# Every fourth tile takes two neighbour rows from a one-hot matmul and 23 from gathers; the order of three other pieces is moved

## The diff under test

Of every four tiles, the third (tile mod 4 = 2) takes two neighbour rows through TensorE and 23 through gathers; the letters D (gathers) and d (one-hot side, one step later) mark its steps, 32 tiles in all. For such a tile, VectorE makes a second one-hot matrix, TensorE one more transpose of a broadcast key and 16 more matmuls, and ScalarE copies 512 columns instead of 256. VectorE's wait for that copy moves ahead of the maxima of rows 16 and on. The loops over pairs of steps become loops over four. Apart from this, ScalarE's sign of the next adjacency tile moves from the start of the step to behind the first probability chunk and the s2 copy, with the squares and TensorE's transposes moved accordingly; in SyncE's program the copies into the first table move ahead of step 0's other transfers; and the scratch area for indirect DMA descriptors is set to 8192 bytes of a partition (the default is 16384).

```diff
--- before.py
+++ after.py
@@ -66,29 +66,31 @@
 PHASES = [
     (0, 2, "nbvpf", "nbvpfgl"),
-    (2, 4, "nbvpfguh", "nbvpfguhs"),
-    (4, 16, "nbvpfguhs", "nbvpfguhs"),
+    (2, 4, "nbvpfguhD", "nbvpfguhsd"),
+    (4, 16, "nbvpfguhs", "nbvpfguhs", "nbvpfguhsD", "nbvpfguhsd"),
     (16, 18, "nbvpguhs", "nbvpguhsol"),
-    (18, 20, "nbvpgusocaL", "nbvpgusoam"),
-    (20, 32, "nbvpgusoamr", "nbvpgusoamr"),
+    (18, 20, "nbvpgusocaLD", "nbvpgusoamd"),
+    (20, 32, "nbvpgusoamr", "nbvpgusoamr", "nbvpgusoamrD", "nbvpgusoamrd"),
     (32, 34, "nbvpgusoamr", "nbvpgusoamrl"),
 ]
 GRAPH_FIRST, GRAPH_LOOPS = 34, 4
 GRAPH_PHASES = [
-    (0, 2, "nbvpgusocamrL", "nbvpgusoamr"),
-    (2, 14, "nbvpgusoamr", "nbvpgusoamr"),
+    (0, 2, "nbvpgusocamrLD", "nbvpgusoamrd"),
+    (2, 14, "nbvpgusoamr", "nbvpgusoamr", "nbvpgusoamrD", "nbvpgusoamrd"),
     (14, 16, "nbvpgusoamr", "nbvpgusoamrl"),
 ]
 LAST_PHASES = [
...
     (130, 132, "socamret", "oamret"),
@@ -100,14 +102,14 @@
 def run_phases(eng, body, phases, base=0):
-    for first, end, even, odd in phases:
-        if end - first == 2:
-            body(base + first, 0, even)
-            body(base + (first + 1), 1, odd)
+    for first, end, *steps in phases:
+        if end - first == len(steps):
+            for i, stages in enumerate(steps):
+                body(base + (first + i), i % 2, stages)
             continue
-        with eng.Fori(0, (end - first) // 2) as pair:
-            body(pair * 2 + (base + first), 0, even)
-            body(pair * 2 + (base + (first + 1)), 1, odd)
+        with eng.Fori(0, (end - first) // len(steps)) as round_:
+            for i, stages in enumerate(steps):
+                body(round_ * len(steps) + (base + (first + i)), i % 2, stages)
 def run_steps(eng, body):
@@ -138,6 +140,13 @@
 def in_slot(tile, slot):
     return (tile - slot) // 2 + 1
+def gathers(tile, slot):
+    if slot == 1:
+        return in_slot(tile, 1) * GATHERED
+    return tile // 4 * (2 * GATHERED - 1) + tile % 4 // 2 * (GATHERED - 1) + GATHERED
 def graph_layers(nc, x, adj, w0, b0, w1, a1, out):
@@ -215,7 +224,7 @@
-        last_key = sb("last_key", [P, 2])
+        last_keys = sb("last_keys", [P, 2, 2])
@@ -245,6 +254,7 @@
+        one_hot2 = sb("one_hot2", [P, TILES_PER_GRAPH, P])
@@ -267,7 +277,8 @@
         z_ps = ps("z_ps", [P, NODES])
         pt_other = byte_ps.rearrange("p (a b) -> p a b", b=P)
         pt_flat = pt_ps[:].rearrange("p a b -> p (a b)")
-        row_ps, pick_ps = pt_flat[:, 0:CH], pt_flat[:, CH:CH + P]
+        row_ps, row2_ps = pt_flat[:, 0:CH], pt_flat[:, CH:2 * CH]
+        pick_ps, pick2_ps = pt_flat[:, CH:CH + P], pt_flat[:, CH + P:CH + 2 * P]
         weights_loaded, x_first_loaded = sem("weights_loaded"), [sem(f"x_first_loaded{i}") for i in range(3)]
         pool_made, dve_consts_made = sem("pool_made"), sem("dve_consts_made")
@@ -283,6 +294,7 @@
+        second_hot_made = sem("second_hot_made")
@@ -336,6 +348,8 @@
             def step(k, slot, stages):
                 nrm, upd, mask, mul = k + NORM_LEAD, k - UPDATE_LAG, k - MASK_LAG, k - MULTIPLY_LAG
+                if at(k, 0):
+                    first_transfers()
                 if at(k, 1):
                     graph_stored(0)
                     for q in range(4):
@@ -371,8 +385,6 @@
                     wait(sp, result_made, mul - 1)
                     wait(sp, x1_stored[1 - slot], in_slot(mul, 1 - slot) * 16)
                     sp.dma_start(x1_att[:, 1 - slot, :], tile_rows(x1_rows, mul)).then_inc(x1_att_loaded[1 - slot], 16)
-                if at(k, 0):
-                    first_transfers()
                 if at(k, 1):
                     second_transfers()
                 elif "l" in stages:
@@ -445,7 +457,7 @@
                             pool.wait_ge(stored, NORM_LEAD // 2 * 16)
                     wait(pool, agg_made, k - 1)
                     hold(pool, picks_made, k + 1)
-                    for i in range(GATHERED):
+                    for i in range(GATHERED - 1 if "D" in stages else GATHERED):
                         pool.indirect_dma_start(
                             out=rows[:, slot, i * CH:(i + 1) * CH], out_offset=None,
                             in_=first_table if "f" in stages else table,
@@ -552,7 +564,6 @@
                 def last_maximum():
-                    dve.wait_ge(row_copied, upd + 1)
                     after(written[1])
                     folded = done(dve.tensor_tensor(agg[:], halves[1], rows[:, slot, (PICKS - 1) * CH:PICKS * CH], ALU.max))
                     after(folded)
@@ -565,6 +576,10 @@
                     dve.tensor_tensor(one_hot[:], pick_ps.unsqueeze(1).broadcast_to(wide),
                                       source_key[:].unsqueeze(2).broadcast_to(wide),
                                       ALU.is_equal).then_inc(one_hot_made, 1)
+                    if "d" in stages:
+                        dve.tensor_tensor(one_hot2[:], pick2_ps.unsqueeze(1).broadcast_to(wide),
+                                          source_key[:].unsqueeze(2).broadcast_to(wide),
+                                          ALU.is_equal).then_inc(second_hot_made, 1)
                 def group_round(part):
@@ -601,7 +616,7 @@
                 def name_picks():
-                    dve.tensor_copy(last_key[:, slot:slot + 1], top_keys[:, GATHERED:PICKS])
+                    dve.tensor_copy(last_keys[:, slot, :], top_keys[:, PICKS - 2:PICKS])
                     dve.tensor_scalar(picks[:, slot, :], top_keys[:, 0:PICKS], -1.0,
                                       table_base[:, bass.ds(k // TILES_PER_GRAPH, 1)], ALU.mult,
                                       ALU.add).then_inc(picks_made, 1)
@@ -674,7 +689,7 @@
                     hold(dve, s2_made, split + 1)
                     dve.tensor_tensor(s2_rest[:], s2_ps, s2_parts[:, split_cols], ALU.subtract).then_inc(rest_made, 1)
                 if "u" in stages:
-                    dve.wait_ge(rows_loaded[slot], in_slot(upd, slot) * (GATHERED * 16))
+                    dve.wait_ge(rows_loaded[slot], gathers(upd, slot) * 16)
                     wait(dve, ha_ps_made, upd)
                     wait(dve, rest_made, upd)
                 if "p" in stages and not at(k, 0):
@@ -692,6 +707,7 @@
                     after(grouped)
                     grouped = group_round(2)
                 if "u" in stages:
+                    dve.wait_ge(row_copied, upd + 1)
                     maximum(range(16, PICKS - 1))
                     last_maximum()
                 if "s" in stages:
@@ -846,27 +862,28 @@
                         wait(act, att_made, mul)
                     act.activation(prob_t[:, q, :, :], chunk_ps, ACT.Copy).then_inc(pt_made, 1)
-                if "b" in stages:
-                    make_sign(k + 2)
                 if "m" in stages:
                     copy_chunk(0)
-                if "b" in stages:
-                    square_half(k + 2, 0)
                 if "s" in stages:
                     hold(act, rest_made, split + 1)
                     middle = slice(PART_ROWS[1], P)
                     act.activation(s2_parts[middle, bass.ds(split % (2 * TILES_PER_GRAPH) * P, P)],
                                    s2_rest[middle, :], ACT.Copy).then_inc(middle_made, 1)
+                if "b" in stages:
+                    make_sign(k + 2)
                 if "a" in stages and "c" not in stages:
                     relu()
                 if "m" in stages:
                     copy_chunk(1)
                 if "b" in stages:
-                    square_half(k + 2, 1)
+                    square_half(k + 2, 0)
                 if "c" in stages and "t" in stages:
                     relu()
                 if "m" in stages:
                     copy_chunk(2)
+                if "b" in stages:
+                    square_half(k + 2, 1)
+                if "m" in stages:
                     copy_chunk(3)
                 if "c" in stages and "t" not in stages:
                     relu()
@@ -886,7 +903,8 @@
                     act.dma_start(tile_rows(x1_rows, upd), x1[:, slot, :]).then_inc(x1_stored[slot], 16)
                 if "g" in stages:
                     hold(act, row_ps_made, k)
-                    act.activation(rows[:, 1 - slot, GATHERED * CH:PICKS * CH], row_ps, ACT.Copy).then_inc(row_copied, 1)
+                    first, made_ps = (PICKS - 2, pt_flat) if "d" in stages else (PICKS - 1, row_ps)
+                    act.activation(rows[:, 1 - slot, first * CH:PICKS * CH], made_ps, ACT.Copy).then_inc(row_copied, 1)
                 if "u" in stages:
                     act.wait_ge(h2_ps_made, upd + 1)
                     wait(act, wh_ps_made, upd)
@@ -988,8 +1006,6 @@
                         pe.wait_ge(row_copied, k - 1)
                     pe.wait_ge(prob_made, mul + 1)
                     transpose_chunk(0)
-                if "b" in stages:
-                    transpose_half(k + 2, 0)
```

(31 more changed lines are left out.)

## The program it belongs to

```
h = relu(layernorm(x))
scores = where(adj != 0, -arange(2048), -inf)
vals, idx = top_k(scores, 25)
feats = where(vals > -inf, h[idx], -inf)          # 25 rows of 256 for each node
agg = feats.max(axis=2)
agg = where(degree <= 25, maximum(agg, 0), agg)
x = x + relu(concat([h, agg]) @ W0 + b0)
# second layer: wh = relu(layernorm(x)) @ W1; x = x + softmax(mask(leaky_relu(s1 + s2.T))) @ wh
```

## Where the time went without the edit

| | |
|---|---|
| median of 3 runs | 4090.09 us (4089.39 to 4091.35) |
| profiled execution | 4089.43 us, span 4087.3 us |
| busy: TensorE matmul (PE), weight load (PEld) | 3307.7 us (81%), 2606.7 us (64%) |
| busy: VectorE (DVE), ScalarE (ACT), GpSimd (POOL) | 3304.6 us (81%), 1914.8 us (47%), 2922.3 us (71%) |
| indirect gathers (L449) | 2688 from table, 384 from first_table |
| granted TensorE clock, mean | 0.924 |

### Its profile

One profiled execution on the slowest core, in us unless ns is written; L12 is line 12 of the kernel. 1 busy time (PEld: TensorE's weight loads), 2 busy tenths in 40 slices (PEclk: granted clock), 3 DMA queues, 4 the chain that ended last, 5 costly groups with the idle time before them and its releaser, 6 DMA issues. The chain is left out here.

```text
span 4087.3 us, 67140 instructions
## 1 busy us (share of the span) xinstructions
PE 3307.7 (81%) x18323; PEld 2606.7 (64%) x18436; DVE 3304.6 (81%) x10200; ACT 1914.8 (47%) x2544; POOL 2922.3 (71%) x3105
## 2 busy tenths in 40 slices
PE   3565578888888888888888888888888888888889
PEld 2444456666666666666676666766666666666667
DVE  6877788878888889888888888888888888887755
ACT  3222235454554545545455444554454554445356
POOL 5777777777777777777777777777777777777700
PEclk9767689999999999999999999999999999999999
DMA  7545666667666776667766676666766667666533
GB/s 253 172 155 160 176 211 206 206 198 219 219 205 204 198 229 213 206 205 196 230 212 205 204 196 231 212 205 201 226 206 211 204 198 215 198 201 186 162 112 110
DMA packets 331379, 812.55 MB, mean 199 GB/s; under 512 B 67940, under 2 KB 199783, under 8 KB 298215
## 3 DMA queue, kind: packets, MB, share of 16 engines
q0 software_dynamic: 147456, 402.85, 35.1%
q1 hardware_dynamic: 131078, 359.98, 24.9%
q10 hardware_dynamic: 52704, 48.00, 3.5%
HBM read 756.02 MB, written 54.53 MB: 198 GB/s over the span
## 5 line engine op out<-in xcount | busy, mean ns | idle before, releaser
L449 POOL DMA_INDIRECT rows<-table,picks x2688 | 2549.8, 949 | 818.9 <-issue 817.6
L1037 PE MATMUL pt_ps<-gather_h,one_hot 128*128 128x256 f32 x4096 | 960.9, 395 | 38.5 <-DVE one_hot L565 38.4
L962 PE MATMUL att_ps<-wh,prob_t 128*128 128x257 f32 (+1 forms) x4096 | 983.0, 383 | 4.5 <-ACT prob_t L847 3.7
L551 DVE TENSOR_TENSOR update_ps<-update_ps,rows 128x256 f32<-128x256 f32 x2816 | 963.8, 417 | 0.0
L1037 PEld LDWEIGHTS pt_ps<-gather_h,one_hot 128*128 128x128 f32 x4096 | 798.7, 198 | 200.4 <-issue 63.7
L962 PEld LDWEIGHTS att_ps<-wh,prob_t 128*128 128x128 f32 x4096 | 750.7, 193 | 99.5 <-ACT prob_t L847 7.9
L449 POOL DMA_INDIRECT rows<-first_table,picks x384 | 364.4, 949 | 148.2 <-issue 116.4
L924 PE MATMUL nbr_ps<-ident_b,nbr_sign 128*128 128x128 bf16 x2048 | 177.1, 236 | 359.9 <-ACT nbr_sign L795 333.9
L924 PEld LDWEIGHTS nbr_ps<-ident_b,nbr_sign 128*128 128x128 bf16 x2048 | 138.7, 105 | 409.0 <-issue 222.2
L884 ACT ACTIVATE h<-x,ln_shift,ln_scale 128x256 f32<-128x256 f32 x128 | 76.8, 600 | 679.6 <-DVE ln_shift L759 679.6
L1030 PE MATMUL update_ps<-w_sb,ha_t 128*128 128x256 f32 x1024 | 308.0, 453 | 89.0 <-ACT ha_t L879 89.0
(11 more groups left out here) (107 smaller groups left out, 4363.9 us busy)
## 6 DMA issues: line engine op xcount, KB each, us to landing
adj_pick<-adj SPq DMA_DIRECT2D x128, 1024.0 KB
adj_att<-adj SPq DMA_DIRECT2D x128, 1024.0 KB, 5.2
rows<-table,picks POOLq DMA_INDIRECT x2688
x_upd<-x SPq DMA_DIRECT2D x128, 128.0 KB, 5.3
x_rows<-x ACTq DMA_DIRECT2D x128, 128.0 KB
x_att<-x_rows SPq DMA_DIRECT2D x128, 128.0 KB
out<-result ACTq DMA_DIRECT2D x128, 128.0 KB
gather_h<-table SPq DMA_DIRECT2D x28, 512.0 KB, 6.0
```

The source lines that it names most:

```text
L449: pool.indirect_dma_start(out=rows[:, slot, i * CH:(i + 1) * CH], out_offset=None, in_=first_table if "f" in stages else table, in_offset= ...
L551: written[i % 2] = done(dve.tensor_tensor(half, half, place, ALU.max))
L962: last = pe.matmul(att_ps[:, 0:CH + 1], prob_t[:, q, j, :], wh[:, bass.ds(place, 1), :], start=node_tile == 0, stop=node_tile == TILES_PER ...
L1037: last = pe.matmul(row_ps, one_hot[:, node_tile, :], gather_h[:, node_tile, :], start=node_tile == 0, stop=node_tile == TILES_PER_GRAPH - 1)
```

## Timing with the edit

Change in run time: -1.2%.

| | before | changed |
|---|---|---|
| median | 4089.76 us (4 runs, 4089.39 to 4091.35) | 4040.09 us (4 runs, 4037.31 to 4040.46) |
| ratio | | 0.9876, 95% interval 0.9864 to 0.9888 |
| span of the profiled execution | 4087.3 us | 4035.5 us |
| mean granted TensorE clock | 0.924 | 0.957 |

A forecast was written before the change was run, and what follows sets the result against it. GpSimd's gathers were taken to bound the kernel: 4090 less 40 us for 32 gathers and 10 us for the start gives 4040 us. With 3 us for held gathers the forecast was 4043 us, range 4033 to 4070.

The forecast's parts named there:

- The price of a gather, and where it binds: GpSimd's program: a gather costs 0.949 us plus 0.305 us of issue and bounds the kernel; 32 fewer save 40.1 us.
- The earlier start: Table copies ahead of step 0's list: first gather at about 31.5 us instead of 41.7, 10 us gained.
- The added work lies beside the path, up to a few us: VectorE (2.3 us more) and TensorE (6.6 us more in four steps) keep up with GpSimd's 119.1 us.
- The allowance of 3 us above the sum: Heavy first steps of each graph: gathers may be held a few us, so likeliest time 3 us above 4040.
- The room on TensorE: TensorE's four steps: freed waiting outweighs added work, keeping its pace inside GpSimd's by less than 1 us a step.
- The wait: TensorE's wait for the sign, 2.4 us a step: most of it, some 9 us in four steps, should go.
- The work: Second pick on TensorE: 16 x 0.395 us and a transpose, 6.6 us in four steps.
- The other side: Sign's wait reappears in TensorE's step, which sets the pace, about 31 us: about 4190 us; chance of slower 0.08.

## Afterwards

### Why the prediction was right in time and wrong in the terms behind the room

The main cause of the measured outcome: GpSimd's unbroken row of indirect gathers sets the time from the first gather to the last, 1.25 us for each, and the attention tail of about 195 us follows it. The change took 32 gathers off that row and started it 11 us earlier. Measured: 4089.8 to 4040.1 us; forecast: 4043, from the sum 4040.

**The price of a gather, and where it binds: right.** 0.949 us plus 0.305 us of issue, 32 times, was put at 40.1 us. Between first and last gather the profile shows 38.5 us less, and a kernel with the moved sign and the early start, but 24 gathers and one pick for every tile, took 4080.1 us, 40.0 us more than the changed one. GpSimd is the least busy of the three loaded engines on the page (71%, against 81% of TensorE and of VectorE), and it binds all the same: its busy time leaves out the 0.3 us of issue behind each gather. The Trainium skill, Perfetto Trace Analysis, section "Identifying the Most-Contended Engine", says that for VectorE, ScalarE and GpSimd occupancy, the time spent executing, picks the bottleneck. By the busy shares VectorE would come ahead of GpSimd here. The runs disagree: VectorE got 2.3 us more in each of 32 steps, and the kernel became faster by what GpSimd lost. With its 934.0 us of issue gaps counted in, GpSimd is taken 94% of the span, and the two ways of reading agree.

**The earlier start: right.** The copies into the first table were put ahead of step 0's other transfers; the first gather was forecast at 31.5 us instead of 41.7, and 10 us were counted; it came at 30.6 us, and with the early start alone the kernel took 4078.7 us against 4089.7, 11.0 us less.

**The added work lies beside the path, up to a few us: it held.** The changed kernel with the second pick's one-hot, matmuls and wider copy left out took 4036.1 and, beside the changed kernel, 4036.4 against 4038.9 us. So the work costs between nothing and some 4 us. The allowance of 3 us above the sum, for gathers held in the heavy first steps of each graph, did not come: the measured time lies on the sum, and in the profiled execution no gather after the first had a gap of over 0.3 us before it.

**The room on TensorE: here a step failed.** The prediction let about 9 us of TensorE's wait for the sign go in four steps, charged 6.6 us for the second pick, and found TensorE a little inside GpSimd's pace, by up to 1 us a step. TensorE did stay inside it, but not by that sum: both sizes were off, and a third term was missing.

- The wait. Between 1000 and 3000 us TensorE's waits for the sign fell from 151.3 to 0.2 us, but 94.7 us of waiting for ScalarE's copy of a chunk of probabilities took their place. The timeline of one step of the changed kernel shows which copy and why:

```profile
2071.88 1.91 ACT L811 ACTIVATE nbr_sign<-adj_pick 128x2048 bf16<-128x2048 int32 x1
...
2073.70 1.95 ACT L841 ACTIVATE e<-z_ps,s 128x2048 f32<-128x2048 f32 x1
...
2075.54 0.59 ACT L863 ACTIVATE prob_t<-pt_ps 128x512 f32<-128x512 f32 x1
...
2076.18 0.66 PE L972 MATMUL pt_ps<-ident,e 128*128 128x128 f32 x4 [1.65 <-ACT prob_t L863]
```

  The second chunk's copy (2075.54) now stands on ScalarE behind the sign of 1.91 us and the relu of 1.95 us, and TensorE's third chunk, which writes the same PSUM tile, waits 1.65 us for it. Net 56.4 us in 67 steps, 0.84 us a step or 3.4 in four, not 9.
- The work. The second row's matmuls kept TensorE busy 120.2 us in 17 doubled tiles, 7.1 us each, and the transpose 0.3: 7.4 us, not 6.6. The mean of 0.395 us was taken for the price of one of 16 matmuls; but each leaves two records that overlap, and a tile's 32 records are busy for 960.9/128 = 7.5 us in the kernel before.
- The clock. By these two alone TensorE would have lost 4 us in four steps. The missing term is that the work also ends waits, and with them stretches at the lower clock. The kernel with 23 gathers and the sign moved, but without the second pick's one-hot, matmuls and wider copy, shows it best, as it runs at the changed kernel's pace. Between 1000 and 3000 us TensorE is busy 1710.3 us in it and 1763.2 us in the changed kernel. The second pick put in 125.3 us, so some 72 us came back from TensorE's other work (about 10 us of that is only a few records less in the window), and its wait for VectorE's maxima fell from 63.2 to 1.1 us. In the kernel without the work, the first layer's matmuls (L1045) after such a wait take nearly twice their time:

```profile
1479.13 0.66 PE L1040 MATMUL update_ps<-ident,h_upd 128*128 128x128 f32 x2 [6.86 <-DVE agg L570]
...
1480.90 3.78 PE L1045 MATMUL update_ps<-w_sb,ha_t 128*128 128x256 f32 x8 [0.69 <-ACT ha_t L892]
```

  That is 3.78 us where most steps take 1.99, and from 1476 to 1488 us the granted clock is 0.50. In the 2000 us these matmuls take over 3.2 us in 19 steps, each time behind one of the 28 waits for the maxima; in the changed kernel they take 2.0 us at most. The groups by line between 1000 and 3000 us, first of the kernel before,

```profile
L1030 PE MATMUL update_ps<-w_sb,ha_t 128*128 128x256 f32 x528 | 140.1, 411 | 45.3 <-ACT ha_t L879 45.3
L979 PE MATMUL z_ps<-s_parts,parts_sum 128*128 (+1 forms) x268 | 90.5, 472 | 0.0
```

then of the kernel without the second pick's work,

```profile
L1045 PE MATMUL update_ps<-w_sb,ha_t 128*128 128x256 f32 x544 | 166.6, 459 | 46.7 <-ACT ha_t L892 46.7
...
L993 PE MATMUL z_ps<-s_parts,parts_sum 128*128 (+1 forms) x268 | 69.5, 382 | 0.0
```

and of the changed kernel,

```profile
L1051 PE MATMUL update_ps<-w_sb,ha_t 128*128 128x256 f32 x536 | 133.6, 392 | 46.0 <-ACT ha_t L896 46.0
...
L1064 PE MATMUL pt_ps<-gather_h,one_hot 128*128 128x256 f32 x544 | 120.2, 379 | 0.0
...
L997 PE MATMUL z_ps<-s_parts,parts_sum 128*128 (+1 forms) x268 | 69.5, 382 | 0.0
```

The two parts of the change do different things. The moved sign makes the score's matmuls short (472 to 382 ns, and 379 with 24 gathers and no second pick), but the lower clock then falls on the first layer's, 411 to 459 ns, and the mean stays at 0.95. The second pick's work fills the wait in front of those, and they fall to 392 ns; with it the granted clock of the stretch is 0.99. How many microseconds the clock alone gave back is not shown, as no run changed it by itself.

**The other side: the mechanism was real.** The strongest way to a slower kernel was that TensorE would set the pace, at about 31 us a step, and the kernel take some 4190 us. With the second pick and the early start kept and only the sign, the squares and the transposes put back, the kernel took 4116.6 us, 26.9 us more than before and 76.5 us more than the changed one; GpSimd was then held until VectorE had formed the maximum, 81.2 us in 43 gaps, the longest 6.0 us. With the sign moved and no second pick nothing was gained beyond the early start (4080.1 us with both, 4078.7 with the early start alone). So neither part stands alone: the move is worth nothing by itself and 76 us under the second pick. And by VectorE's wait for gathered rows the room is nearly spent: it is down from 147.8 to 9.5 us in 2000. Only some 39 us of that are the 17 second one-hot matrices; VectorE's wait for the copy at TensorE's end of the step (s_parts) rose from 56.7 to 138.4 us.

### What to carry to other kernels

An engine whose issue gaps are not counted as busy can bind at 71%; look for a row of equal gaps with no releaser, and price one item with its gap. Before work is moved onto a neighbour, find the waits there that the move itself can free, and ask which dependence comes next when they go: here 151 us of waiting came back as 95. A part that gains nothing when tried alone may still be what makes another part pay, so try it in both settings. And compare a line's mean duration over all the variants before a change in it is put down to one part: the score's matmuls were short with the moved sign alone.

### What the runs showed of the hardware that was not expected

More work on TensorE came with shorter times of its other work. The mean granted clock over the execution was 0.924 before, 0.924 with the early start alone, 0.920 with the early start and the moved sign, 0.927 and 0.925 in two profiled executions of the kernel with 23 gathers and no second pick's work, 0.957 and 0.954 in two with that work, 0.947 with the work and the sign in its old place. It follows the second pick's work, not the number of gathers. In steps of 3 us, windows of the kernel before show where the clock goes down (busy time of TensorE, its weight loads, VectorE, ScalarE and GpSimd, then the granted clock, DMA share and GB/s):

```profile
2003.00:2006.00 3.00, 0.98 (x12) 0.91 (x12) 2.19 (x8) 2.51 (x5) 2.39 (x3) 1.00 0.39 117
2006.00:2009.00 3.00, 2.76 (x12) 2.19 (x10) 3.00 (x10) 2.12 (x4) 2.29 (x3) 0.64 0.84 284
2009.00:2012.00 3.00, 3.00 (x20) 2.47 (x19) 3.00 (x11) 1.08 (x2) 2.19 (x3) 0.79 0.71 266
...
2033.00:2036.00 3.00, 0.81 (x8) 0.57 (x6) 1.83 (x7) 2.46 (x5) 2.39 (x3) 1.00 0.56 143
```

After 3 us in which TensorE was busy for 0.98, the clock falls to the lower of its two levels (1.2 of 2.4 GHz) for a part of the next 6 us, and comes back at work. Not every such gap is followed by it: from 2033 to 2036 us TensorE was busy for 0.81 and the clock stayed at 1.00, as it did in the 6 us behind. The Trainium skill, TensorE: Matmul & The Clock Gate, section "What's actually happening", says that the default state is throttled and activity releases the throttle; by that rule, the trace agrees where the clock falls: the gap comes first, then the low clock, then the full one. Where in the step the gap stands is not what raised the clock: with the sign moved and no second pick the mean was 0.920. Between 1000 and 3000 us it goes with the time that TensorE is idle: 0.95 with 305 us idle before, 0.95 with 294 us with the early start and the moved sign and with 290 us in the kernel without the second pick's work, 0.97 with 260 us with the sign put back, and 0.99 with 237 us in the changed kernel (2000 us less the busy time of each).
